# A decoder in four layers: maxima of narrow cross-attention in half products, and grouped-query attention in overlapped slots

## The chip, the cores and the metric

One core of a Trainium2 chip runs the whole program in one launch. The metric is the device time in microseconds (us) of one execution; less is better.

## The reference

A pre-norm decoder of four layers on x of 16 sequences x 100 tokens x 128 channels with a context of 16 x 1444 x 64. Each sublayer adds to x. Two sublayers of layer 1 matter here:

- cross-attention (stage L1_cross): 16 heads of 8 channels, softmax over 1444 context positions, with biases and an output projection;
- the first half of the sublayer named ffn (stage L1_gqa): on z = layernorm(x), y = z + attention(rmsnorm(z)) with 16 query heads and 4 key and value heads of 8 channels (each key head serves four query heads), rotary embedding of queries and keys, a causal mask and an output projection. The experts that follow (stage L1_experts) read y.

## The kernel before

Every sublayer is a stage (`Stage`) that runs after the one before it; inside a stage each engine has its own hand-written instruction list, and semaphores order them. Names in the profile: L_cross stands for all four cross-attention stages (told apart by line: L2xxx of the narrow one, `cross_narrow_stage`), L_self for self-attention (two stages), L_gqa for `gqa_stage`. The order of work is the order in which these lists are written.

**Narrow cross** (`cross_narrow_stage`). Sixteen sequences one after the other, each in N = 12 chunks of 128 context positions. In chunk n TensorE makes transposed scores of all heads in four lanes of 32 rows (`scoresT`, L2332) and subtracts each query's maximum by a product with one row (L2335), ScalarE takes exponentials (L2453), and TensorE multiplies the chunk before with the values (`attend`, L2345). `scoresT` of chunk n waits for the exponentials of chunk n-1, since there is one set of banks. The maxima come one sequence ahead from FP16 products (`scores`, L2320): the 1600 query-head rows in TILES = 13 tiles of 128, times three cuts of the 1444 keys, are PIECES = 39 products of 128 rows, each reduced by VectorE (`maximum`, L2219) from one of two banks; product j waits for the reduction of j-2. PLACES says in which chunk and at which of three places in it (after scoresT, after the job, after attend) each piece stands. Chunks 2 to 9 also hold one of eight jobs that prepare the sequence after the next (`job`: turning x, queries, keys in three cuts L2304, values in three parts L2309), chunk 0 the output projection, chunk 10 the turning of the maxima (`turn_maxima`). Then VectorE copies them (`take_maxima`), SP stores them with two DMAs, waits, and loads them as a row for the next sequence (`load_maxima`, L2125 to L2128); the next sequence's first scoresT waits for that. POOL multiplies the queries with a table of heads (`prepare_q`, L2179, 128x1600).

**Grouped-query** (`gqa_stage`, helper class `Attention`). Four groups of U = 4 sequences, in a hardware loop. Ahead of each group, in series: layernorm of X into Z, mean square, scaling (VectorE with POOL's power), transposes, one product with all weights, copies, rotation on rows (L3090 to L3095), copies of the keys for every head, transposes of queries and keys. Then eight halves (8 heads of one sequence each): POOL sets the queries of 16 heads apart with zeros (L3056), TensorE makes 8 small score products over 128 rows (L744), VectorE adds the mask (L778), takes the maximum (L782), subtracts (L785), ScalarE exponentiates (L807), VectorE sums (L793), TensorE turns the probabilities (L753), ScalarE copies them (L813), TensorE multiplies with the values (L763), VectorE weighs (L802), TensorE turns (L3155) and projects (L3160), VectorE adds to Z (L3119).

**Self-attention** (`self_attention_stage`) is not touched but is built as the new stage is: SLOTS = 32 slots in one unrolled list. In slot N TensorE turns the probabilities of slot N-3 (`turn`), in odd slots projects (`project_out`, L1053, waiting for ScalarE's copy L1165 of the attended values), makes scores of N (L1066), makes keys of the next group, and attends N-3 (L1079); VectorE does maximum (L957), two subtractions (L960), the sum of slot N-1 (L965) and its reciprocal; POOL scales the probabilities (L924) and then masks them (L926); ScalarE copies turned probabilities, exponentiates (L1162), and copies attended values in even slots.

## Time and profile before

| | us |
|---|---|
| median of three runs | 5204.15 |
| the three runs | 5194.81, 5204.15, 5228.36 |
| the profiled execution | 5214.44 |
| its span | 5212.7 |
| narrow cross in it | 764.8 |
| grouped-query stage in it | 300.1 |

The profile is of one execution; its span is the time from the first to the last instruction. PE is TensorE, PEld its weight load, DVE is VectorE, ACT is ScalarE, POOL is GpSimd, SP starts DMAs. The granted clock is the share of TensorE's full 2.4 GHz that it was given, over a stretch. In timelines the times of several equal instructions of an engine are merged (x8), and what stands in brackets is idle time before and what ended it.

### The profile page before, as it was taken

What the parts mean: (1) busy time and instruction counts of PE and PEld (TensorE: products, weight loads), DVE (VectorE), ACT (ScalarE), POOL (GpSimd) and SP (SyncE); (2) the same over time, 40 slices, a digit from 0 to 9 for tenths busy, and PEclk for the clock granted to TensorE, in tenths of its full rate; (3) what the DMA queues carried; (4) which work ended last, traced back from release to release, by engine and by line L of the source; (5) the groups of instructions that cost most, each with busy time, mean ns of one, the idle gap of its engine ahead of it and who ended that gap; (6) DMA issues with size and microseconds to landing.
All of it is one profiled execution on the core that took longest, in us unless ns stands there. A gap on an engine that the chain in (4) does not pass through costs nothing. (4 is left out here: it accounts for less than half of the span.)

```text
span 5212.7 us, 75062 instructions
## 1 busy us (share of the span) xinstructions
PE 4142.1 (79%) x25244; PEld 2236.7 (43%) x25244; DVE 2922.5 (56%) x7156; ACT 1712.3 (33%) x2523; POOL 973.6 (19%) x868
## 2 busy tenths in 40 slices
PE   5668699999977579999967777883568799999962
PEld 2234344444445434444456655542234344444431
DVE  5566565566545546656456544336446566565646
ACT  0034244444432125545511210221144244444420
POOL 1246222222200121111011000000026222222100
PEclk8789699999988769999966877785679699999985
DMA  1000000000000110000000000220000000000000
GB/s 37 0 5 1 22 7 7 9 6 9 3 22 0 16 14 10 11 11 10 5 19 0 3 2 0 49 48 1 16 7 1 22 7 7 8 6 9 3 7 6
DMA packets 112820, 55.80 MB, mean 11 GB/s; under 512 B 102686, under 2 KB 108254, under 8 KB 111710
## 3 DMA queue, kind: packets, MB, share of 16 engines
q1 hardware_dynamic: 112606, 53.12, 4.3%
q8 instruction: 114, 1.87, 0.1%
q14 instruction: 100, 0.82, 0.1%
...
## 5 line engine op out<-in xcount | busy, mean ns | idle before, releaser
L1707 DVE TENSOR_REDUCE L_cross_score_max_parts<-L_cross_scores 128x1 f32<-128x512 f32 (+1 forms) x1344 | 815.1, 652 | 523.4 <-PE L_cross_scores L1853 515.1
L1966 ACT ACTIVATE L_cross_expsT<-L_cross_scoresT 128x800 f32<-128x800 f32 x768 | 608.6, 835 | 732.6 <-PE L_cross_scoresT L1868 732.4
L1868 PE MATMUL L_cross_scoresT<-L_cross_q,L_cross_keys 64*128 64x400 f32 x3072 | 617.1, 511 | 21.9 <-DMA L_cross_q<-L_cross_max_by_tile 21.9
L1877 PE MATMUL L_cross_attended<-L_cross_expsT,L_cross_z 128*64 128x400 f32 x3072 | 601.5, 513 | 0.0
L2219 DVE TENSOR_REDUCE L_cross_score_max_parts<-L_cross_scores 128x1 f32<-128x512 f32 (+1 forms) x624 | 391.4, 654 | 255.2 <-PE L_cross_scores L2320 252.2
L1853 PE MATMUL L_cross_scores<-L_cross_keys_half,L_cross_q_half 64*128 64x512 f16 (+1 forms) x1344 | 341.3, 379 | 44.1 <-DVE L_cross_score_max_parts L1707 36.8
L2453 ACT ACTIVATE L_cross_expsT<-L_cross_scoresT 128x800 f32<-128x800 f32 x352 | 275.5, 834 | 304.8 <-PE L_cross_scoresT L2335 304.8
L1868 PEld LDWEIGHTS L_cross_scoresT<-L_cross_q,L_cross_keys 64*128 64x128 f32 x3072 | 284.9, 189 | 162.1 <-issue 47.9
L1853 PEld LDWEIGHTS L_cross_scores<-L_cross_keys_half,L_cross_q_half 64*128 64x128 f16 x1344 | 92.2, 93 | 453.7 <-DVE L_cross_score_max_parts L1707 320.9
L1877 PEld LDWEIGHTS L_cross_attended<-L_cross_expsT,L_cross_z 128*64 128x64 f32 x3072 | 186.7, 136 | 226.5 <-issue 185.4
L2320 PE MATMUL L_cross_scores<-L_cross_keys_half,L_cross_q_half 128*128 128x512 f16 (+1 forms) x624 | 221.1, 394 | 4.5 <-DVE L_cross_score_max_parts L2219 3.7
L2332 PE MATMUL L_cross_scoresT<-L_cross_q,L_cross_keys 32*128 32x400 f32 x1536 | 187.1, 557 | 34.0 <-DMA L_cross_max_row<-L_cross_max_flat 21.8
L174 POOL TENSOR_TENSOR L_cross_x_norm_rstd<-L_cross_x_norm_var_eps,_cross_x_norm_minus_half 100x1 f32<-100x1 f32 x48 | 26.9, 559 | 959.9 <-DVE L_cross_x_norm_var_eps L147 959.9
L2345 PE MATMUL L_cross_attended<-L_cross_expsT,L_cross_v 128*17 128x200 f32 x2816 | 154.7, 338 | 0.0
L2320 PEld LDWEIGHTS L_cross_scores<-L_cross_keys_half,L_cross_q_half 128*128 128x128 f16 x624 | 54.2, 97 | 202.6 <-DVE L_cross_score_max_parts L2219 166.0
L1665 POOL TENSOR_TENSOR L_cross_q_half<-L_cross_q,const 128x400 f16<-128x400 f32 x64 | 54.5, 854 | 407.0 <-ACT L_cross_q L1957 407.0
L926 POOL TENSOR_TENSOR L_self_probs<-L_self_probs,const 100x800 f32<-100x800 f32 x64 | 122.6, 1916 | 9.7 <-issue 0.9
L924 POOL TENSOR_TENSOR L_self_probs<-L_self_probs,L_self_prob_inv 100x800 f32<-100x800 f32 x64 | 98.9, 1545 | 122.9 <-DVE L_self_prob_inv L967 122.7
L1667 POOL TENSOR_TENSOR L_cross_keys_half<-L_cross_keys,const 128x512 f16<-128x512 f32 x96 | 99.8, 1041 | 115.6 <-ACT L_cross_keys L1959 115.6
L957 DVE TENSOR_REDUCE L_self_score_max<-L_self_scores 100x8 f32<-100x800 f32 x64 | 63.2, 988 | 80.3 <-PE L_self_scores L1066 80.3
L1066 PE MATMUL L_self_scores<-L_self_keys,L_self_xT 128*100 128x400 f32 x256 | 106.4, 542 | 0.0
L3644 PE MATMUL L_bits_bank<-const,L_bits_h 100*128 100x100 f32 x128 | 25.5, 380 | 100.8 <-DVE L_bits_h L3550 100.8
...
## 6 DMA issues: line engine op xcount, KB each, us to landing
...
```

The source lines that it names most:

```text
L926: nc.gpsimd.tensor_tensor(p[b][:, :, :], p[b][:, :, :], mask, ALU.mult).then_inc(probs_ready.sem, 1)
L1066: last = nc.tensor.matmul(s_ps[N % 2][0:T, b, 0:4 * T], xT[g % 2][:, 0, tokens(n // 2)], keys[g % 2][:, h:h + 4, tokens(n // 2)], start=Tr ...
L1707: nc.vector.tensor_reduce(top3[:, at, k:k + 1], s_ps[s][:, 0:width], AX.X, ALU.max).then_inc(s_read.sem, 1)
L1853: nc.tensor.matmul(s_ps[s][:, 0:width], q16[i][on, tile_cut(tile)], keys16[i][on, PIECES[k]], start=True, stop=True).then_inc(s_made.sem, 1)
L1868: last = nc.tensor.matmul(t_ps[n % 2][:, s, 0:GROUP], keys[i][on, c * 128:(c + 1) * 128], q[i][on, f * GROUP:(f + 1) * GROUP], start=True, ...
L1877: last = nc.tensor.matmul(o_ps[64 * s:64 * s + 64, 0:GROUP], z[i][:, c, 0, :], p[n % 4][:, s, :], start=(c == 0), stop=(c == STEPS_UNIT - 1))
L1966: nc.scalar.activation(p[n % 4][:, :, :], t_ps[n % 2][:, :, 0:GROUP], ACT.Exp, scale=scale).then_inc(exp_done.sem, 1)
L2219: nc.vector.tensor_reduce(top3[:, t, k:k + 1], s_ps[j % 2][:, 0:width], AX.X, ALU.max).then_inc(s_read.sem, 1)
L2320: nc.tensor.matmul(s_ps[j % 2][:, 0:width], queries, keys16[i % 2][:, CUTS[k]], start=True, stop=True).then_inc(s_made.sem, 1)
L2332: nc.tensor.matmul(t_ps[:, r, 0:BLOCK], keys[i % 3][lane(r), n * 128:(n + 1) * 128], q[i % 3][lane(r), :, :].rearrange("p a t -> p (a t)") ...
L2345: last = nc.tensor.matmul(o_ps[32 * r:32 * r + PAIR_ROWS, two], v[i % 3][:, n, 2 * r + t, :], exps(i, n)[:, r, two], start=(n == 0 and t = ...
L2453: last = nc.scalar.activation(dst[0:m, 2 * half:2 * half + 2, :], t_ps[0:m, 2 * half:2 * half + 2, 0:BLOCK], ACT.Exp, scale=scale)
```

## The change

Narrow cross: the maxima come from two products of 64 rows for each piece, over the first eight heads (partitions 0 to 63) and the last eight (64 to 127), each into its own bank and with its own reduction. 800 columns of queries, padded to 896, make 7 tiles, so there are 21 pairs; the places are two a chunk and three in chunk 9. One store of the maxima for two.

Grouped-query: 32 unrolled slots as in self-attention, the next group's preparation spread over slots 0 to 6. Queries and keys are projected as columns, together with a version with the halves of each head swapped (the weights are packed so), and the rotation is two products with tables and an addition on columns. The keys of four heads that share a key head are set apart in a strip of 32 rows (`kz`), so one product of 400 columns makes scores of four heads; the mask is added by a product of an identity and a mask in BF16. The values have 32 columns for each key head. Layernorm and scaling of rows are on ScalarE; POOL scales probabilities.

```diff
-    TILES = -(-H * T // 128)
...
-    PART = PIECES + 1
-
-    PLACES = [(c, place) for c in range(TURN_STEP) for place in (0, 1, 2, 2)][:PIECES]
+    HALF_TILES = -(-H * T // 256)
+    PADDED = HALF_TILES * 128
+    PIECES = 3 * HALF_TILES
+    PART = 2 * PIECES + 1
+
+    PLACES = [(c, place) for c in range(TURN_STEP) for place in ((0, 2) if c < TURN_STEP - 1 else (0, 1, 2))]
...
-        q16 = [st.sb(f"q_half{i}", [128, H, T], FP16) for i in range(2)]
+        q16 = [st.sb(f"q_half{i}", [128, PADDED], FP16) for i in range(2)]
...
-                sp.dma_start(max_flat[:, 0:whole].rearrange("a (n x) -> (a n) x", x=128), max_of_tile[0:TILES - 1, :]).then_inc(max_stored.sem, 16)
-                sp.dma_start(max_flat[:, whole:H * T], max_of_tile[TILES - 1:TILES, 128 - rest:128]).then_inc(max_stored.sem, 16)
-                sp.wait_ge(max_stored.sem, max_stored.at(b, 31))
-                sp.dma_start(max_row[i % 2][0:128:32, :], max_flat.rearrange("a (r x) -> (a r) x", r=4)).then_inc(max_loaded.sem, 16)
+                sp.dma_start(max_flat.rearrange("s (n x) -> (s n) x", x=128), max_of_tile[:, :]).then_inc(max_stored.sem, 16)
+                sp.wait_ge(max_stored.sem, max_stored.at(b, 15))
+                sp.dma_start(max_row[i % 2][0:128:32, :], max_flat[:, 0:H * T // 2].rearrange("s (r x) -> s r x", r=2)).then_inc(max_loaded.sem, 16)
...
-                nc.gpsimd.tensor_tensor(q16[i % 2][:, :, :], qs[:, :].unsqueeze(1).to_broadcast([128, H, T]), all_heads, ALU.mult).then_inc(job_done.sem, 1)
+                nc.gpsimd.tensor_tensor(q16[i % 2][:, 0:H // 2 * T].rearrange("p (h t) -> p h t", t=T), qs[:, :].unsqueeze(1).to_broadcast([128, H // 2, T]),
...
+                for s in range(2):
+                    dve.wait_ge(s_made.sem, s_made.at(b, 2 * j + s))
+                    at = HALF_TILES * s + t
+                    nc.vector.tensor_reduce(top3[:, at, k:k + 1], s_ps[s][:, 0:width], AX.X, ALU.max).then_inc(s_read.sem, 1)
...
-                if j >= 2:
-                    pe.wait_ge(s_read.sem, s_read.at(b, j - 2))
-                elif j == 0 and not first:
-                    pe.wait_ge(s_read.sem, s_read.at(b, -1))
                 width = CUTS[k].stop - CUTS[k].start
-                queries = q16[i % 2][:, :, :].rearrange("p h t -> p (h t)")[:, cut]
-                nc.tensor.matmul(s_ps[j % 2][:, 0:width], queries, keys16[i % 2][:, CUTS[k]], start=True, stop=True).then_inc(s_made.sem, 1)
+                for s in range(2):
+                    if j >= 1:
+                        pe.wait_ge(s_read.sem, s_read.at(b, 2 * (j - 1) + s))
+                    elif s == 0 and not first:
+                        pe.wait_ge(s_read.sem, s_read.at(b, -1))
+                    on = slice(64 * s, 64 * s + 64)
+                    nc.tensor.matmul(s_ps[s][:, 0:width], q16[i % 2][on, cut], keys16[i % 2][on, CUTS[k]], start=True, stop=True).then_inc(s_made.sem, 1)
...
-                if j % 4 == 3 and j // 4 < JOBS:
-                    start_job(JOBS + j // 4)
+                if j % 2 == 1 and j // 2 < JOBS:
+                    start_job(JOBS + j // 2)
...
+    swapped = lambda a: a.reshape(C, -1, 2, DH8 // 2)[:, :, ::-1].reshape(C, -1)
+    wq = w[p + "wq"]
...
+    return [("g1", w[p + "g1"][:, None]), ("wq", wq), ("wq_swapped", swapped(wq)), ("wk", wk), ("wk_swapped", swapped(wk)), ("wv", w[p + "wv"]),
+            ("wo", wo.reshape(128, WAYS * C))]
...
+    SLOTS, LATER = GROUPS * HALVES, 3
+
+    NORM_AT, APPLY_AT, SQUARES_AT, SCALE_AT, TURN_AT, Q_AT, K_AT, V_AT = 0, 1, 2, 3, 4, 5, 6, 6
...
+        identity16, mask16 = st.sb("identity_half", [T, T], BF16), st.sb("mask_half", [T, WAYS, T], BF16)
...
+        kT = [st.sb(f"kT{b}", [128, TOK]) for b in range(2)]
+        swapped = st.sb("halves_swapped", [128, TOK])
+        kz = [st.sb(f"keys_apart{b}", [128, WAYS, T]) for b in range(2)]
+        v = [st.sb(f"v{b}", [T, U, KV_HEADS, STRIP]) for b in range(2)]
...
+            nc.gpsimd.memset(minus_one[:, :], -1.0)
+            for vv in v:
+                nc.gpsimd.memset(vv[:, :, :, :], 0.0)
...
-                    nc.gpsimd.tensor_tensor(qz[u % 2][:, :, :], qT[:, u * T:(u + 1) * T].unsqueeze(1).to_broadcast([128, HEADS8, T]),
-                                            heads.unsqueeze(2).to_broadcast([128, HEADS8, T]), ALU.mult).then_inc(qz_ready.sem, 1)
...
+            nc.gpsimd.tensor_tensor(mask16[:, :, :], future.unsqueeze(1).to_broadcast([T, WAYS, T]), core.ones[0:T, 0:T].unsqueeze(1).to_broadcast([T, WAYS, T]),
+                                    ALU.mult).then_inc(tables_ready.sem, 1)
...
+                nc.gpsimd.tensor_tensor(norm.rstd[:, :], norm.var[:, :], norm.half[:, :], ALU.pow)
...
+            def set_apart(M):
+                if M % U == 0:
...
+                own = kT[M // U % 2][:, tokens(M % U)].unsqueeze(1).to_broadcast([128, WAYS, T])
+                nc.gpsimd.tensor_tensor(kz[M % 2][:, :, :], own, heads, ALU.mult).then_inc(kz_ready.sem, 1)
...
+            for N in range(SLOTS + 1):
+                g, n = N // HALVES, N % HALVES
+                if N % 2 == 0 and N // 2 + 1 < NB and n != HALVES - 2:
+                    set_apart(N // 2 + 1)
+                if N >= 1:
+                    b = (N - 1) % 4
+                    pool.wait_ge(summed.sem, summed.at(0, N - 1))
+                    nc.gpsimd.tensor_tensor(p[b][:, :, :], p[b][:, :, :], inv[:, b, :].unsqueeze(2).to_broadcast([T, 8, T]), ALU.mult).then_inc(probs_ready.sem, 1)
+                if g + 1 < GROUPS:
+                    if n == NORM_AT:
+                        scales(g + 1)
+                    elif n == SQUARES_AT:
+                        norm.power(pool, g + 1, 1)
+                    elif n == HALVES - 1:
+                        set_apart(N // 2 + 1)
...
+                nc.vector.tensor_tensor(by_member(dst[:, :]), by_member(t_ps[:, 0, 0:TOK]), cos, ALU.mult)
+                nc.vector.tensor_tensor(by_member(swapped[:, :]), by_member(t_ps[:, 1, 0:TOK]), sin, ALU.mult)
...
+                nc.vector.tensor_tensor(dst[:, :], dst[:, :], swapped[:, :], ALU.add).then_inc(ready.sem, 1)
...
+                dve.wait_ge(scores_made.sem, scores_made.at(0, N))
+                nc.vector.tensor_reduce(top[:, N % 4, :], src, AX.X, ALU.max)
...
+                for b in range(2):
+                    last = nc.vector.tensor_tensor(dst[:, b], src[:, b], top[:, N % 4, b * 4:b * 4 + 4].unsqueeze(2).to_broadcast([T, 4, T]), ALU.subtract)
+                last.then_inc(shifted.sem, 1)
...
+                nc.vector.tensor_reduce(total[:, N % 4, :], p[N % 4][:, :, :], AX.X, ALU.add)
...
+                nc.vector.reciprocal(inv[:, N % 4, :], total[:, N % 4, :]).then_inc(summed.sem, 1)
...
+            for N in range(SLOTS + LATER + 1):
+                g, n = N // HALVES, N % HALVES
+                if leaving(N) is not None:
+                    finish(leaving(N))
+                if N < SLOTS:
+                    soften(N)
+                if 1 <= N <= SLOTS:
+                    add_up(N - 1)
+                if g + 1 < GROUPS:
+                    if n == NORM_AT:
+                        statistics(g + 1)
+                    elif n == SQUARES_AT:
+                        squares(g + 1)
+                    elif n == Q_AT:
+                        rotate(g + 1, q_made, qT[(g + 1) % 2], qT_ready)
+                    elif n == K_AT:
+                        rotate(g + 1, k_made, kT[(g + 1) % 2], kT_ready)
...
+            def turn(N):
+                m, before = N - LATER, (N - 1) % HALVES
+                pe.wait_ge(probs_ready.sem, probs_ready.at(0, m))
+                if before in (Q_AT, K_AT) and N - 1 < SLOTS - HALVES:
+                    ready = qT_ready if before == Q_AT else kT_ready
+                    pe.wait_ge(ready.sem, ready.at((N - 1) // HALVES + 1))
+                elif m >= 1:
...
+                for h in range(8):
+                    last = nc.tensor.transpose(t_ps[0:T, h // 4, h % 4 * T:(h % 4 + 1) * T], p[m % 4][:, h, :], core.identity[0:T, 0:T])
+                last.then_inc(pT_made.sem, 1)
...
+                pe.wait_ge(oT_ready.sem, oT_ready.at(0, m))
+                if N < SLOTS - HALVES and n == TURN_AT + 1:
+                    pe.wait_ge(xT_ready.sem, xT_ready.at(N // HALVES + 1))
...
+                for a in range(WAYS):
+                    last = nc.tensor.matmul(out_ps[0:T, 0:C], oT[:, a, :], wo[:, a, :], start=(a == 0), stop=(a == WAYS - 1))
+                last.then_inc(out_made.sem, 1)
...
+            def scores(N):
+                g, n = N // HALVES, N % HALVES
+                u = n // 2
+                if N >= 2:
+                    pe.wait_ge(shifted.sem, shifted.at(0, N - 2))
+                if n % 2 == 0:
+                    pe.wait_ge(kz_ready.sem, kz_ready.at(0, N // 2))
+                if n == 0:
+                    pe.wait_ge(qT_ready.sem, qT_ready.at(g))
+                for b in range(2):
+                    r = 2 * (n % 2) + b
+                    nc.tensor.matmul(s_ps[N % 2][0:T, b, 0:4 * T], qT[g % 2][lane(r), tokens(u)], kz[N // 2 % 2][lane(r), :, :].rearrange("p a t -> p (a t)"),
+                                     start=True, stop=False)
+                for b in range(2):
+                    last = nc.tensor.matmul(s_ps[N % 2][0:T, b, 0:4 * T], identity16[:, :], mask16[:, :, :].rearrange("p a t -> p (a t)"), start=False, stop=True)
+                last.then_inc(scores_made.sem, 1)
...
+            def attend(m):
+                g, u = m // HALVES, m % HALVES // 2
+                pe.wait_ge(pT_ready.sem, pT_ready.at(0, m))
...
+                for b in range(2):
+                    r = 2 * (m % 2) + b
+                    last = nc.tensor.matmul(o_ps[lane(r), 0:4 * T], v[g % 2][:, u, r, :], pT[:, 4 * b:4 * b + 4, :].rearrange("p h t -> p (h t)"), start=True, stop=True)
+                last.then_inc(attended.sem, 1)
...
+                if g + 1 < GROUPS and n in (Q_AT, K_AT):
...
+                        pe.wait_ge(xT_ready.sem, xT_ready.at(g + 1))
+                        project_pair(g + 1, ("wq", "wq_swapped"), q_made)
+                    else:
+                        project_pair(g + 1, ("wk", "wk_swapped"), k_made)
...
+                    if n == TURN_AT:
+                        turn_x(g + 1)
+                    else:
+                        project_values(g + 1)
...
+            def apply(g):
+                act.wait_ge(norm.rstd_ready.sem, norm.rstd_ready.at(g, 0))
+                for u in range(U):
+                    last = nc.scalar.activation(member(Z, g, u), member(X, g, u), ACT.Identity, scale=norm.rstd[:, u:u + 1], bias=offset[:, u:u + 1])
+                last.then_inc(z_ready.sem, 1)
...
+                nc.scalar.activation(xT[:, :], out_ps[:, 0:TOK], ACT.Copy, scale=w("g1")).then_inc(xT_ready.sem, 1)
...
+            for N in range(SLOTS + LATER):
+                g, n, m = N // HALVES, N % HALVES, N - LATER
+                if m >= 0:
+                    act.wait_ge(pT_made.sem, pT_made.at(0, m))
+                    nc.scalar.copy(pT[:, :, :].rearrange("p (b h) t -> p b (h t)", b=2), t_ps[0:T, :, 0:4 * T]).then_inc(pT_ready.sem, 1)
+                if N < SLOTS:
+                    act.wait_ge(shifted.sem, shifted.at(0, N))
+                    nc.scalar.activation(p[N % 4][:, :, :], p[N % 4][:, :, :], ACT.Exp, scale=DH8 ** -0.5).then_inc(exp_done.sem, 1)
+                if m >= 0 and m % 2 == 1:
+                    act.wait_ge(attended.sem, attended.at(0, m))
+                    nc.scalar.copy(oT[:, :, :], o_ps[:, 0:4 * T].rearrange("p (a t) -> p a t", a=WAYS)).then_inc(oT_ready.sem, 1)
+                if g + 1 < GROUPS:
+                    if n == APPLY_AT:
+                        apply(g + 1)
+                    elif n == SCALE_AT:
+                        scale_rows(g + 1)
+                    elif n == TURN_AT:
+                        copy_x(g + 1)
+                    elif n == V_AT:
+                        copy_values(g + 1)
...
+            ("rope_cos_turned", np.tile(np.cos(angle).T, (HEADS8, 1))),
```

## Rows read from the trace of the kernel before

**Rows 1.** Windows by stage: us, busy of each engine (instructions), granted clock, DMA share, GB/s
```profile
1856.00:2620.80 764.80, 717.78 (x6836) 320.23 (x6836) 432.13 (x770) 365.96 (x544) 117.57 (x111) 0.94 0.04 10
...
2620.80:2920.90 300.10, 206.10 (x1408) 191.87 (x1408) 196.36 (x424) 55.24 (x80) 54.01 (x26) 0.64 0.02 8
...
2580.00:2600.00 20.00, 14.00 (x204) 5.76 (x204) 0.77 (x1) 11.38 (x15) 0.00 (x0) 1.00 0.01 2
...
500.00:540.00 40.00, 26.42 (x226) 18.11 (x224) 17.42 (x30) 11.05 (x15) 20.28 (x12) 0.71 0.00 1
```

**Rows 2.** Timeline of TensorE, one chunk of narrow cross: start us, us, engine line
```profile
2239.62 0.95 PE L2332 MATMUL L_cross_scoresT<-L_cross_q,L_cross_keys 32*128 32x400 f32 x8
...
2240.68 0.35 PE L2320 MATMUL L_cross_scores<-L_cross_keys_half,L_cross_q_half 128*128 128x420 f16 x1
...
2240.96 1.12 PE L2304 MATMUL L_cross_misc<-L_cross_ctxT,weights 64*128 64x512 f32 x2
...
2243.14 0.57 PE L2320 MATMUL L_cross_scores<-L_cross_keys_half,L_cross_q_half 128*128 128x512 f16 x2
...
2243.64 0.62 PE L2332 MATMUL L_cross_scoresT<-L_cross_q,L_cross_keys 32*128 32x400 f32 x4
```

**Rows 3.** Timeline, two chunks of the last sequence of narrow cross
```profile
2602.06 0.95 PE L2332 MATMUL L_cross_scoresT<-L_cross_q,L_cross_keys 32*128 32x400 f32 x8 [0.86 <-ACT L_cross_expsT L2453]
...
2604.85 0.95 PE L2332 MATMUL L_cross_scoresT<-L_cross_q,L_cross_keys 32*128 32x400 f32 x8 [0.86 <-ACT L_cross_expsT L2453]
```

**Rows 4.** Timeline, a pair of half products in the other cross-attention
```profile
4402.43 0.39 PE L1853 MATMUL L_cross_scores<-L_cross_keys_half,L_cross_q_half 64*128 64x512 f16 x2
...
4402.66 1.51 PE L1868 MATMUL L_cross_scoresT<-L_cross_q,L_cross_keys 64*128 64x400 f32 x8
...
4402.85 1.29 DVE L1707 TENSOR_REDUCE L_cross_score_max_parts<-L_cross_scores 128x1 f32<-128x512 f32 x2 [0.20 <-PE L_cross_scores L1853]
```

**Rows 5.** Tile view of the stored maxima: ns min/median/max
```profile
L2126 SPq DMA_DIRECT2D L_cross_max_flat<-L_cross_max_by_tile x16: 249/249/254, 1911.0 to 2573.6; - x16
```

**Rows 6.** Tile views, grouped-query stage: first and last start us
```profile
L142 DVE BATCH_NORM_STATS2 L_gqa_norm_stats<-X x16: 275/276/295, 2620.9 to 2840.3; 100x6 f32 x12, 100x6 f32<-100x128 f32 x4
...
L744 PE MATMUL L_gqa_scores<-L_gqa_kT,L_gqa_qz x512: 250/374/488, 2644.0 to 2903.9; 128*100 128x100 f32 x171
```

**Rows 7.** Timeline, a slot of self-attention from one maximum to the next
```profile
448.69 0.99 DVE L957 TENSOR_REDUCE L_self_score_max<-L_self_scores 100x8 f32<-100x800 f32 x1 [1.27 <-PE L_self_scores L1066]
...
450.85 0.87 ACT L1162 ACTIVATE L_self_probs<-L_self_probs 100x800 f32<-100x800 f32 x1
...
451.10 0.89 PE L1039 MATMUL L_self_turned<-const,L_self_probs 100*100 100x100 f32 x8 [0.69 <-POOL L_self_probs L926]
...
451.63 0.47 ACT L1165 COPY L_self_oT<-L_self_attended 128x400 f32<-128x400 f32 x1
...
452.16 1.12 PE L1053 MATMUL L_self_out_ps<-weights,L_self_oT 128*100 128x128 f32 x8 [0.16 <-ACT L_self_oT L1165]
...
453.11 1.51 PE L1066 MATMUL L_self_scores<-L_self_keys,L_self_xT 128*100 128x400 f32 x4
...
454.72 0.99 DVE L957 TENSOR_REDUCE L_self_score_max<-L_self_scores 100x8 f32<-100x800 f32 x1 [1.12 <-PE L_self_scores L1066]
```

**Rows 8.** Timeline, VectorE of self-attention, two maxima with no idle time between
```profile
512.92 0.99 DVE L957 TENSOR_REDUCE L_self_score_max<-L_self_scores 100x8 f32<-100x800 f32 x1 [1.12 <-PE L_self_scores L1066]
...
516.13 0.97 DVE L957 TENSOR_REDUCE L_self_score_max<-L_self_scores 100x8 f32<-100x800 f32 x1
```

**Rows 9.** Tile view of self-attention's probabilities: ns min/median/max
```profile
L924 POOL TENSOR_TENSOR L_self_probs<-L_self_probs,L_self_prob_inv x64: 1521/1524/1864, 353.4 to 4051.5; 100x800 f32<-100x800 f32 x64
...
L960 DVE TENSOR_TENSOR L_self_probs<-L_self_scores,L_self_score_max x128: 564/570/576, 347.6 to 4046.2; 100x400 f32<-100x400 f32 x128
```

**Rows 10.** Source view of the subtraction in grouped-query attention
```profile
L785 DVE TENSOR_TENSOR L_gqa_probs<-L_gqa_probs,L_gqa_score_max x64: 561/575/3232, 2649.2 to 2907.2; 100x400 f32<-100x400 f32 x64
```

**Rows 11.** Tile view of Z: rows scaled on ScalarE
```profile
L1121 ACT ACTIVATE Z<-X,L_self_minus_mean_rstd,L_self_norm_rstd x32: 478/480/524, 307.1 to 3919.8; 100x128 f32<-100x128 f32 x32
```

292 lines of the change are left out of this document (154 added, 138 removed).

## Prediction

> **What bounds the kernel now.** Two stages are changed, so I read them apart. First the windows by stage [rows 1]: narrow cross takes 764.8 us, TensorE busy for 717.8, its granted clock 0.94 (nearly always the upper level, 2.4 GHz); grouped-query attention takes 300.1 us, TensorE busy 206, VectorE 196, POOL 54, clock 0.64, so mostly the lower level, 1.2 GHz. The first stage is bound by TensorE, the second by no engine: it is a chain of short steps.
>
> Then TensorE's timeline of one narrow-cross chunk with a job in it [rows 2]. From one transposed score product (2239.62) to the next (2243.64) are 4.02 us, nearly all work. A piece of scores takes the line from 2240.68 to 2240.96, 0.28 us; two, with the wait for a maximum between, take 0.50 at the end. The floor of a chunk stands in the last sequence, which has neither scores nor jobs [rows 3]: 2.79 us, set by the exponentials. A job chunk is 1.2 us above it, and that is what the change can reach.
>
> Then the grouped-query stage: its first statistics start at 2620.9, its first score product at 2644.0 [rows 6]. In these 23 us one engine at a time works, and they come before each of four groups. What the stage becomes is the scheme that self-attention already has here, so the slots of that stage are my model [rows 7 to 9].
>
> **Narrow cross, part by part.** A piece was one product over 128 rows; it becomes two over 64, one per half of the heads. The other cross-attention has that form, and there a pair holds TensorE from 4402.43 to 4402.66, 0.23 us [rows 4]: the halves run beside each other. Four pieces in a job chunk (0.28 + 0.28 + 0.50 = 1.06, the fourth taken like the first) become two pairs (0.46): 0.6 us less. Five chunks of a sequence are of this form: 3.0 us. Chunk 0, with the output projection in the job's place, gives 0.5. Chunks 1 to 3 have no long job and are near the floor; two pairs mean four maxima of 0.65 us [rows 4], 2.6 us of VectorE in a chunk of some 3, and the second half of a later pair waits for the reduction of the earlier: 0.1 each, 0.3. Chunk 9 gets three pairs for three pieces: nothing. At the end one of two stores of the maxima leaves SP's queue, 0.25 us of issue [rows 5], ahead of the load for which the next sequence waits. Sum 4.05 us; 14 sequences have both scores and jobs beside them: 57 us. The query product on POOL, halved, and the zeroing lie beside TensorE's first jobs: nothing. Three more reductions a sequence (42 for 39) are 2 us on a VectorE busy 432 of 765 us [rows 1]: hidden, but for chunks 1 to 3 as counted. Bounds: 28 us, if only job chunks gain and a third is lost to waits; 72, if chunks 1 to 3 and 9 gain 0.3 each.
>
> A rule speaks against this part. In [rows 4] the pair is followed after 0.23 us by products that also have 64 rows. The Trainium skill (TensorEngine Tiling (Array Packing), Key Properties) says that a change of tiling mode drains the engine. By it a pair set between products of 32 and of 128 rows, as here, would pay a drain on each side that the row doesn't show; a piece pays it today too, so by the rule the sum moves only if such a drain is longer, and no row shows that.
>
> **Grouped-query attention, part by part.** *Prologue.* The same links as today (statistics, root, rows, squares, root, rows, turning, projections, rotation, keys set apart): the scaling of rows moves to ScalarE (eight of 0.48 us [rows 11]), two pairs of 400-column products and two rotations stand for small transposes and copies. I take 25 us to the first maximum for today's 23 and a product, and it is paid once, not four times.
>
> *A slot.* The mask goes from VectorE to a product; a slot is maximum, two subtractions, sum, reciprocal, as in self-attention, which takes 3.21 us with no idle time (512.92 to 516.13 [rows 8]). Even slots can have that pace; there are 32 slots.
>
> *Into an odd slot.* TensorE does the output projection ahead of the scores, and it waits for ScalarE's copy, which stands behind the slot's exponentials. [Rows 7] show this chain whole: maximum 448.69, exponentials 450.85, copy 451.63, projection 452.16, scores 453.11, next maximum 454.72, 6.03 us. The projection stays as it is (four products); the scores, 1.61 us, become two products in lanes of 32 rows and two mask products. Lane products and short ones together hold the line for 1.06 us in narrow cross (2239.62 to 2240.68 [rows 2]); here the mask's two are whole ones: 1.25. So 6.03 - 0.36 = 5.65.
>
> *Slots that prepare the next group*, at full clock: 0 to 1 (statistics, in the slack) 5.65; 1 to 2, 3.2; 2 to 3, where ScalarE is late by four rows of 0.48, 6.2; 3 to 4, 3.2; 4 to 5, where the projection waits for the turned rows that ScalarE copies after the exponentials, 6.9. The rotation of the queries ends slot 5 and TensorE may not turn probabilities before it: 3.2 + the rotation (two like [rows 9]'s subtraction at 0.57, an addition at 0.58 [rows 10]; 1.75) + eight transposes 0.9 [rows 7] + scores 1.25 + 0.1 = 7.2. The keys' rotation likewise, with a projection of 0.95: 8.2. Out of slot 7 the keys are set apart behind POOL's scaling: 3.2 + 1.52 [rows 9] + some 0.85 + 1.25 + 0.2 = 7.0. Sum 47.4 a group, three times 142; the last group 32 (four of 5.65, three of 3.2); the end from the last maximum to the last addition 11; the first slots have no projection, 4 to 5 less. With the prologue 206 us at full clock.
>
> *The clock.* At 1.2 GHz an odd slot is longer by 1.1 (scores) and 0.9 (projection); with the other links about 14 us a group, 8 in the last, 3 at the end: 258 us. Which is it? The closest row is self-attention's last quarter, the same slots with no keys to project: clock 0.71, TensorE busy 26.4 of 40 us [rows 1]. I get some 33 busy of 47, much the same. Half and half gives 232, a gain of 68 us; bounds 42 and 94.
>
> *Port of POOL and VectorE.* A subtraction with both inputs in SBUF took up to 3232 ns for a usual 575 [rows 10]; from PSUM it never took more than 576, with POOL at work most of the time [rows 9]. The new one reads PSUM; the rotation's addition reads SBUF twice and starts when POOL's scaling has some 0.4 us left, six times: 2 us, within the sum. The Trainium skill (SBUF — State Buffer, Who interferes with whom) states it as a lock held for the whole instruction; by it each of these additions could wait for all of a scaling, 9 us instead of 2. The trace agrees that such a wait exists.
>
> Elsewhere: wider tables and weights (about 0.1 and 0.4 MB) load beside other work; the table may push the start by up to 0.5 us, taken as nothing.
>
> **Sum.** The profiled execution took 5214.4 us; 5214.4 - 57 - 68 = 5089. It lay 10 us above the median of 5204.15, so on that footing the forecast is **5079 us**, 2.4% less. About 1% is what a measurement of this kernel tells from no change.
>
> **Rivals.** *A. The grouped-query stage stays at 1.2 GHz*: 258 us there. For it: the stage has 0.64 today and every slot has waits. Against: 0.71 in the model's rows. 5204 - 57 - 42 = 5105. *B. Maxima bind narrow cross*: if each pair waits for its halves' reductions also in job chunks, these give 0.2 for 0.6 and the rest nothing: about 18 us; 5204 - 18 - 68 = 5118. For it: VectorE does four reductions, 2.6 us, in a chunk. Against: a job chunk has 3.4. *C. The halves and lanes do not run beside each other*, so the change doesn't do what it says: 42 half products for 39 whole ones at 0.3 are 14 us more in 15 sequences, and lane scores 0.7 longer in odd slots cost 12 to 15: 5204 + 14 - 54 = 5164, within 1%. Against: [rows 4]. *D. Slower: the clock falls in narrow cross.* With fewer columns TensorE waits for exponentials in more chunks; at 1.2 GHz its some 36 us of work in a sequence become 72, about 30 us more. The gains of 125 us are gone from four sequences in 15 on, and with eight it is 5204 - 125 + 240 = 5319. For it: 0.64 in the stage behind it. Against: in the last sequences TensorE was busy only 14 of 20 us, and the clock was 1.00 [rows 1].
>
> **How the numbers follow.** Forecast 0.62, A 0.16, B 0.10, C 0.07, D 0.05. The grouped-query stage at full clock (94) with narrow cross at 66 gives 5044, and 10 of scatter between runs 5034; at the other end 35 and 42 give 5127, with some scatter 5135. From 5034 to 5135 holds the forecast, A and B. Faster by over 1%: forecast, A, B and part of C, 0.90; within 1%: most of C and mild forms of D, 0.06; slower: 0.04.
>
> **What would show it.** Narrow cross near 708 us, with job chunks of 3.4 us and the clock above 0.9; half products in pairs starting within 0.05 us of each other. Grouped-query near 232: a first maximum at 25 us, even slots 3.2, odd 5.7 (7.6 at the lower clock), the gaps before slots 6, 7 and 8 at 7 to 8, ScalarE's exponentials ahead of the projection in every odd slot. Wrong would be: a stage above 260 (a link that I left out), POOL rather than ScalarE before the projection, or a narrow cross where TensorE waits for maxima in job chunks.

## The result, and the profile after

The changed kernel takes 5158.27 us (median of four runs, 5142.90 to 5163.53) against 5214.18 for the kernel before in the same comparison: a ratio of 0.989, with a 95% interval from 0.9847 to 0.9934. The forecast was 5079 us with a range of 5034 to 5135. The direction was right; the gain, 56 us, is less than half of the 125 that the prediction summed up. The forecast started from a median of 5204.15 for the kernel before; from there the measured gain leads to 5148, which is outside the range too.

The profiled execution took 5163.53 us, its span is 5161.7, 51.0 less than before. I cut both spans at the first statistics of each stage. What lies ahead of narrow cross, unchanged, took 6.1 us more (1863.1 for 1857.0). Narrow cross took 740.8 for 763.8, 23 less where 57 were forecast; grouped-query attention 266.9 for 300.3, 33 less where 68 were; all that follows 0.5 less. Both parts fell short by half or more.

The two stages in the windows of the kernel after (us; busy time and instructions of PE, PEld, DVE, ACT, POOL; granted clock, DMA share, GB/s), to be held against [rows 1]:

```profile
1863.10:2603.90 740.80, 688.31 (x6882) 318.06 (x6880) 451.22 (x818) 366.29 (x544) 96.32 (x109) 0.93 0.04 11
2603.90:2870.80 266.90, 221.51 (x784) 106.11 (x784) 132.18 (x277) 72.80 (x121) 73.76 (x71) 0.56 0.03 9
```

In narrow cross TensorE is busy for 29 us less than before and VectorE for 19 more. In the second line the granted clock is 0.56, lower than before, and TensorE, which was busy for 206 of 300 us, now is for 221 of 267, with 784 products for 1408. One chunk with a job, from the timeline of narrow cross (the counterpart of [rows 2]):

```profile
2235.86 0.39 PE L2325 MATMUL L_cross_scores<-L_cross_keys_half,L_cross_q_half 64*128 64x512 f16 x2
...
2236.18 0.95 PE L2337 MATMUL L_cross_scoresT<-L_cross_q,L_cross_keys 32*128 32x400 f32 x8
2236.29 1.29 DVE L2223 TENSOR_REDUCE L_cross_score_max_parts<-L_cross_scores 128x1 f32<-128x512 f32 x2 [1.12 <-PE L_cross_scores L2325]
...
2237.24 0.78 PE L2325 MATMUL L_cross_scores<-L_cross_keys_half,L_cross_q_half 64*128 64x512 f16 x2
...
2237.72 1.12 PE L2308 MATMUL L_cross_misc<-L_cross_ctxT,weights 64*128 64x512 f32 x2
...
2239.57 0.35 PE L2325 MATMUL L_cross_scores<-L_cross_keys_half,L_cross_q_half 64*128 64x420 f16 x2
...
2239.85 0.95 PE L2337 MATMUL L_cross_scoresT<-L_cross_q,L_cross_keys 32*128 32x400 f32 x8
```

From scoresT (2236.18) to scoresT (2239.85) it is 3.67 us for 4.02. The pair at 2239.57 holds TensorE for 0.28 us. The pair at 2237.24 holds it until the job starts at 2237.72, 0.48: VectorE reduces the two halves of the pair before until 2236.29 + 1.29 = 2237.58, and only then may the second bank be written again. Chunk 9, with three pairs:

```profile
2250.64 0.95 PE L2337 MATMUL L_cross_scoresT<-L_cross_q,L_cross_keys 32*128 32x400 f32 x8
...
2253.18 0.68 PE L2325 MATMUL L_cross_scores<-L_cross_keys_half,L_cross_q_half 64*128 64x512 f16 x2
...
2253.60 2.47 DVE L2223 TENSOR_REDUCE L_cross_score_max_parts<-L_cross_scores 128x1 f32<-128x512 f32 x4 [0.19 <-PE L_cross_scores L2325]
...
2253.78 0.87 PE L2350 MATMUL L_cross_attended<-L_cross_expsT,L_cross_v 128*17 128x200 f32 x16
...
2254.59 0.71 PE L2325 MATMUL L_cross_scores<-L_cross_keys_half,L_cross_q_half 64*128 64x420 f16 x2
...
2255.23 0.95 PE L2337 MATMUL L_cross_scoresT<-L_cross_q,L_cross_keys 32*128 32x400 f32 x8
```

It takes 4.59 us (3.98 before). VectorE's reductions follow each other nearly without idle time (four from 2253.60 on, 0.19 us idle before them), and the last two pairs hold TensorE for 0.60 and 0.64 us (2253.18 to 2253.78, 2254.59 to 2255.23).

An odd and an even slot of grouped-query attention, from the timeline (maximum to maximum):

```profile
2743.83 0.99 DVE L3159 TENSOR_REDUCE L_gqa_score_max<-L_gqa_scores 100x8 f32<-100x800 f32 x1 [5.12 <-PE L_gqa_scores L3269]
...
2745.99 0.87 ACT L3349 ACTIVATE L_gqa_probs<-L_gqa_probs 100x800 f32<-100x800 f32 x1 [6.82 <-DVE L_gqa_probs L3162]
2746.76 0.47 ACT L3352 COPY L_gqa_oT<-L_gqa_attended 128x400 f32<-128x400 f32 x1
...
2747.29 2.03 PE L3252 MATMUL L_gqa_out_ps<-weights,L_gqa_oT 128*100 128x128 f32 x8 [0.58 <-ACT L_gqa_oT L3352]
...
2749.25 1.66 PE L3266 MATMUL L_gqa_scores<-L_gqa_keys_apart,L_gqa_qT 32*100 32x400 f32 x4
...
2751.85 0.99 DVE L3159 TENSOR_REDUCE L_gqa_score_max<-L_gqa_scores 100x8 f32<-100x800 f32 x1 [2.21 <-PE L_gqa_scores L3269]
...
2753.16 1.57 PE L3236 MATMUL L_gqa_turned<-const,L_gqa_probs 100*100 100x100 f32 x8
...
2754.66 1.66 PE L3266 MATMUL L_gqa_scores<-L_gqa_keys_apart,L_gqa_qT 32*100 32x400 f32 x4
...
2756.24 0.91 PE L3269 MATMUL L_gqa_scores<-L_gqa_mask_half,L_gqa_identity_half 100*100 100x400 bf16 x2
...
2757.17 1.55 PE L3281 MATMUL L_gqa_attended<-L_gqa_probsT,L_gqa_v 100*32 100x400 f32 x4
2757.26 0.99 DVE L3159 TENSOR_REDUCE L_gqa_score_max<-L_gqa_scores 100x8 f32<-100x800 f32 x1 [2.12 <-PE L_gqa_scores L3269]
```

The odd slot takes 8.02 us, the even one 5.41. The projection at 2747.29 waits for ScalarE's copy behind the exponentials, as forecast. In the even slot TensorE has no wait at all: turning (from 2753.16), scores, mask and values stand one behind the other, 1.50, 1.58, 0.93 and about 1.5 us, which makes the slot.

### The profile page after: what moved, and what is told of

Same layout as the page of the kernel before. It is cut to its first block and busy times, and to the rows that moved or that the text cites. A ratio compares the mean times of both kernels' runs of the same rounds, so it can differ in the third digit from the quotient of the medians.

```text
span 5161.7 us, 73567 instructions
## 1 busy us (share of the span) xinstructions
PE 4133.4 (80%) x24668; PEld 2151.3 (42%) x24668; DVE 2878.9 (56%) x7056; ACT 1730.3 (34%) x2563; POOL 972.8 (19%) x915
## 5 line engine op out<-in xcount | busy, mean ns | idle before, releaser
L1707 DVE TENSOR_REDUCE L_cross_score_max_parts<-L_cross_scores 128x1 f32<-128x512 f32 (+1 forms) x1344 | 814.9, 652 | 527.3 <-PE L_cross_scores L1853 518.8
L2223 DVE TENSOR_REDUCE L_cross_score_max_parts<-L_cross_scores 128x1 f32<-128x512 f32 (+1 forms) x672 | 409.9, 652 | 215.9 <-PE L_cross_scores L2325 210.0
L1853 PE MATMUL L_cross_scores<-L_cross_keys_half,L_cross_q_half 64*128 64x512 f16 (+1 forms) x1344 | 341.8, 381 | 44.0 <-DVE L_cross_score_max_parts L1707 36.7
L1853 PEld LDWEIGHTS L_cross_scores<-L_cross_keys_half,L_cross_q_half 64*128 64x128 f16 x1344 | 92.0, 94 | 454.8 <-DVE L_cross_score_max_parts L1707 316.8
L2325 PE MATMUL L_cross_scores<-L_cross_keys_half,L_cross_q_half 64*128 64x512 f16 (+1 forms) x672 | 194.8, 396 | 11.4 <-DVE L_cross_score_max_parts L2223 9.5
L2325 PEld LDWEIGHTS L_cross_scores<-L_cross_keys_half,L_cross_q_half 64*128 64x128 f16 x672 | 51.6, 94 | 195.7 <-DVE L_cross_score_max_parts L2223 148.2
L3832 PE MATMUL L_bits_bank<-const,L_bits_h 100*128 100x100 f32 x128 | 25.5, 380 | 100.2 <-DVE L_bits_h L3738 100.2
```

What stands on the lines that cost most here:

```text
L1707: nc.vector.tensor_reduce(top3[:, at, k:k + 1], s_ps[s][:, 0:width], AX.X, ALU.max).then_inc(s_read.sem, 1)
L1853: nc.tensor.matmul(s_ps[s][:, 0:width], q16[i][on, tile_cut(tile)], keys16[i][on, PIECES[k]], start=True, stop=True).then_inc(s_made.sem, 1)
L2223: nc.vector.tensor_reduce(top3[:, at, k:k + 1], s_ps[s][:, 0:width], AX.X, ALU.max).then_inc(s_read.sem, 1)
L2325: nc.tensor.matmul(s_ps[s][:, 0:width], q16[i % 2][on, cut], keys16[i % 2][on, CUTS[k]], start=True, stop=True).then_inc(s_made.sem, 1)
```

## The experiments

The lengths of chunks below are those of the fifth sequence, from one scoresT to the next in each kernel's timeline:

| chunk | 0 | 1 | 2 | 3 | 4 | 5 | 6 | 7 | 8 | 9 | 10 | 11 | sum |
|---|---|---|---|---|---|---|---|---|---|---|---|---|---|
| before | 4.26 | 3.05 | 2.98 | 3.15 | 4.05 | 4.02 | 3.90 | 4.08 | 4.05 | 3.98 | 2.92 | 2.99 | 43.4 |
| after | 3.94 | 2.91 | 3.10 | 3.15 | 3.67 | 3.67 | 3.36 | 3.73 | 3.70 | 4.58 | 2.92 | 2.99 | 41.7 |
| half maxima | 3.94 | 2.86 | 2.86 | 2.90 | 3.32 | 3.31 | 3.21 | 3.35 | 3.34 | 3.90 | 2.91 | 3.03 | 38.9 |
| third pair early | 4.86 | 3.14 | 2.98 | 3.24 | 3.62 | 3.70 | 3.52 | 3.54 | 3.74 | 3.81 | 2.92 | 2.87 | 41.9 |
| pair in attend | 5.32 | 3.61 | 3.38 | 3.57 | 3.60 | 3.45 | 3.57 | 3.60 | 3.48 | 3.59 | 2.91 | 2.85 | 42.9 |
| pairs early | 3.58 | 3.14 | 2.97 | 3.25 | 3.61 | 3.71 | 3.51 | 3.55 | 3.74 | 3.81 | 2.91 | 3.15 | 40.9 |

**Narrow cross alone** (`gqa_stage` as before, the rest as after).

> Narrow cross as changed, grouped-query attention as before. Theory 1 (the parts are independent): narrow cross takes 741 us as in the profile after, grouped-query attention 300 us as before, so about 24 us of 5204 are gained, a ratio near 0.995. Theory 2 (the 24 us are an accident of disturbed sequences): narrow cross lands above 755 us and the ratio at 1.00.

Measured: ratio 0.9927, interval 0.9909 to 0.9945. The stages in its windows:

```profile
1862.40:2597.20 734.80, 682.11 (x6881) 316.54 (x6880) 451.57 (x819) 366.10 (x544) 96.19 (x108) 0.94 0.04 10
2597.20:2902.10 304.90, 210.06 (x1408) 196.21 (x1408) 196.66 (x425) 55.48 (x81) 54.21 (x26) 0.62 0.02 8
```

Narrow cross takes 734.8 us. In seven further profiles in which that stage is as in the kernel after it took 729.9 to 733.6. The 740.8 of the profile after is the highest: three of its sequences met a late load of the maxima and took 44.6 to 49.0 us, and the others have fewer or shorter waits of this kind. By single profiles the part gains 23 to 34 us. The profile before had four such sequences itself. Without them a sequence goes from 43.4 to 41.6 us (the fifth has this length in the profiles with narrow cross as after, but for the 41.7 of the profile after), and 14 times 1.8 us are 25. The gain is real; the ratio says 38 with 9 on either side. Grouped-query attention stays near 300.

**Maxima over half the columns.**

```diff
-                    nc.vector.tensor_reduce(top3[:, at, k:k + 1], s_ps[s][:, 0:width], AX.X, ALU.max)
+                    nc.vector.tensor_reduce(top3[:, at, k:k + 1], s_ps[s][:, 0:width // 2], AX.X, ALU.max)
```

> Kernel after, where the maxima of narrow cross are taken over the first half of each bank's columns (the other half of the keys is left out of the maxima), so each of the 42 reductions of a sequence is about 0.27 us shorter. Theory waits for maxima: job chunks go from 3.67 to 3.4 us, chunk 9 from 4.58 to some 3.7, an undisturbed sequence from 41.6 to some 39.3. Rival, the half products themselves are dearer between products of 32 and 128 rows: chunks 4 to 9 stay within 0.1 us of 3.67, 3.67, 3.36, 3.74, 3.70 and 4.58.

```profile
1861.90:2545.80 683.90, 629.60 (x6881) 300.69 (x6880) 285.60 (x819) 365.80 (x544) 96.38 (x109) 0.95 0.05 11
```

```profile
2122.82 0.39 PE L2325 MATMUL L_cross_scores<-L_cross_keys_half,L_cross_q_half 64*128 64x512 f16 x2
...
2123.14 0.95 PE L2337 MATMUL L_cross_scoresT<-L_cross_q,L_cross_keys 32*128 32x400 f32 x8
...
2124.20 0.39 PE L2325 MATMUL L_cross_scores<-L_cross_keys_half,L_cross_q_half 64*128 64x512 f16 x2
...
2124.43 1.02 PE L2308 MATMUL L_cross_misc<-L_cross_ctxT,weights 64*128 64x512 f32 x2
...
2126.46 0.95 PE L2337 MATMUL L_cross_scoresT<-L_cross_q,L_cross_keys 32*128 32x400 f32 x8
```

The first line is its window of narrow cross, the others a chunk of its timeline. Job chunks take 3.21 to 3.35 us, a little less than the forecast had (3.4), and the stage 683.9. TensorE does the same products; only the reductions are shorter, and the maxima leave out half of the keys. So the halves do run beside each other, and what was missing is wait for VectorE: 2.8 us in a sequence. The pair at 2124.20, followed by products of 64 rows, holds TensorE for 0.23 us. The pair at 2122.82, which has the products of 32 rows behind it, holds it for 0.32. The Trainium skill (TensorEngine Tiling (Array Packing), Key Properties) has such a change of mode drain the engine; between these two pairs the trace has at most 0.09 us for it.

**The third pair in chunk 0, and a pair inside attend.**

```diff
-    PLACES = [... for place in ((0, 2) if c < TURN_STEP - 1 else (0, 1, 2))]
+    PLACES = [... for place in ((0, 2) if c > 0 else (0, 1, 2))]
```

> Kernel after, with the third pair of chunk 9 of narrow cross moved to chunk 0 (the output projection stands there); two pairs in every other chunk. Theory waits for maxima: chunk 9 goes from 4.58 to some 3.7 us, since it holds four reductions for six; chunk 0, 3.94 now, becomes about 4.3, since VectorE's six reductions need 3.9; a sequence gains 0.5 us, the stage 7. Rival, chunk 9 is long for another reason (its long job): it stays above 4.3, and chunk 0 gets longer by 0.3 to 0.6.

Chunk 9 falls to 3.81, but chunk 0 grows to 4.86, by 0.92 for the 0.36 expected. The timeline of its chunk 0 shows the reason, since here the two halves of a pair lie apart:

```profile
2089.02 0.35 PE L2325 MATMUL L_cross_scores<-L_cross_keys_half,L_cross_q_half 64*128 64x420 f16 x1
2089.61 0.35 PE L2325 MATMUL L_cross_scores<-L_cross_keys_half,L_cross_q_half 64*128 64x420 f16 x1 [0.25 <-DVE L_cross_score_max_parts L2223]
2089.89 0.95 PE L2337 MATMUL L_cross_scoresT<-L_cross_q,L_cross_keys 32*128 32x400 f32 x8
```

The second half waits for a reduction and holds TensorE until scoresT at 2089.89. The sequence takes 41.9 us and the stage 739.0, where a gain of 0.5 and 7 was expected: a miss. Three pairs in one chunk cost at least as much in chunk 0 as in chunk 9.

> As the run before, and the second pair of each chunk stands in the middle of the products with the values (after their first eight), not behind them, so that the two pairs of a chunk are spaced more evenly. Theory waits for maxima: job chunks go from 3.67 to 3.4 us, a sequence from 41.6 to 39.5 with the moved third pair, the stage from some 735 to 705. Rival, the price is in the change between products of 64 rows and others, which now stand in one more place: job chunks stay at 3.67 or get longer.

```diff
                 for t in range(2):
+                    if t == 1:
+                        for j in pieces:
+                            scores(b + 1, i + 1, j, False)
```

A miss: the sequence is 42.9 us, longer than 41.7, and the stage 755.5. Job chunks settle at 3.45 to 3.6 and the chunks without a job rise to the same length (3.61, 3.38, 3.57 for 2.91, 3.10, 3.15). In chunk 1 both halves of the second pair wait for reductions, here the first:

```profile
2057.47 0.39 PE L2325 MATMUL L_cross_scores<-L_cross_keys_half,L_cross_q_half 64*128 64x512 f16 x1 [0.32 <-DVE L_cross_score_max_parts L2223]
```

A pair every 1.7 us or more is what VectorE's 1.29 and the 0.4 until a half product can be read allow, and now the chunks without a job have that pace too. That bunched pairs overlap with the exponentials there is my reading; the waits and the price are measured. The rival of the expectation has a share: a half of the products with the values holds TensorE for 0.46 us in this run (2068.03 to 2068.49), while both together held it for 0.80 in the run with half maxima (2122.02 to 2122.82). So the break in the middle costs some 0.12 us a chunk, and no run separates the two over a sequence.

**Two pairs made a chunk 11 early.**

```diff
+    PLACES = [(-1, 0), (-1, 2)] + [(c, place) for c in range(TURN_STEP) for place in (0, 2)][1:]
```

> Kernel after with the first two of the 21 pairs of maxima made one chunk 11 earlier, in the sequence before, where TensorE waits for the stored maxima anyway; chunk 0 then has one pair, chunk 9 two. Theory waits for maxima: chunk 9 from 4.58 to 3.8, chunk 0 from 3.94 to 3.6, chunk 11 from 2.87 to 3.2, a sequence from 41.6 to 40.7, the stage 12 us shorter. If the pairs in chunk 11 delay the next sequence's first products by as much as they free elsewhere: a sequence stays at 41.3 to 41.9.

A sequence takes 40.9 us, chunk 9 3.81, chunk 0 3.58, chunk 11 3.15, all as expected. The stage takes 725.1, 5 to 9 us less than in the seven profiles with the pairs late; 12 were expected.

**Idle products ahead of the slots, and in them.** Each is a product of the identity with 112 of its columns into the unread end of a bank that TensorE is about to write.

```diff
+            fill(50, s_ps[0][:, 0, :])
             turn_x(0)
...
+                fill(5, out_ps)
+                pe.wait_ge(oT_ready.sem, oT_ready.at(0, m))
```

> Kernel after, with 79 idle products (128 rows, 112 columns, results never read) in TensorE's waits ahead of the first slot of grouped-query attention only. Clock theory (the stage is long because TensorE runs at 1.2 GHz, where its own work of a slot, 5.4 us, exceeds VectorE's 3.2): the first slots run at 2.4 GHz; if the clock then holds by itself, the stage takes some 215 to 230 us; if it falls again in the slots, it takes 255 to 262 and the later slots are again 8.0 and 5.4. Links theory (other links make the slots long): even where the granted clock is 1.00 the slots keep 8.0 and 5.4.

```profile
2595.30:2860.70 265.40, 230.86 (x942) 120.23 (x942) 132.17 (x276) 72.58 (x121) 73.67 (x71) 0.62 0.03 9
2599.00:2622.50 23.50, 22.60 (x175) 19.26 (x176) 7.14 (x21) 4.00 (x11) 2.88 (x4) 1.00 0.15 64
2622.70:2649.50 26.80, 22.02 (x74) 10.07 (x70) 17.66 (x42) 10.11 (x19) 10.09 (x10) 0.50 0.00 1
```

The stage hardly moves (265.4). The clock was at full level from 4 us into the stage, all through what lies ahead of the slots, and at half from just after the first maximum (2620.1). Groups 2 and 3 took 61.1 and 63.9 us, the last 48.3 with slots of 8.0 and 5.4 as before. A full clock at the start doesn't last.

> As the run before, with idle products also in the slots' waits: five ahead of the wait for the copied attended values in odd slots, two in even ones, eight at the changes of group and ahead of turning in slots 6 and 7. They are extra work of TensorE. Clock theory: the granted clock goes above 0.85, odd slots 5.7 to 6.2, even ones 3.2 to 3.6, the stage 215 to 235 us. If the clock stays at the lower level, the fillers cost: odd slots 9.4, even ones 6.2, the stage 295 to 305 us. Links theory: the clock may rise, and the slots stay near 8.0 and 5.4.

```profile
2589.30:2831.70 242.40, 209.48 (x1290) 136.63 (x1290) 132.22 (x277) 72.35 (x121) 73.79 (x71) 0.87 0.03 11
```

Clock 0.87, 242.4 us, a ratio of 0.9828 (0.9791 to 0.9865), with 506 products more in the count of the windows. In the last group even slots take 3.40 us and odd ones 6.0 (the first, partly at half clock, 6.8), against 5.40 and 8.02. The clock theory holds: no link of VectorE, ScalarE or POOL was changed. The stage is above the 215 to 235 expected, since part of the first group and every change of group were at half clock, and the fillers cost 0.2 to 0.4 a slot.

**Without the mask products.**

> Kernel after, without the mask products (the causal mask is left out). Clock theory (at 1.2 GHz TensorE's own work sets every slot): each slot is shorter by the two products' 0.85 us, even ones 4.55, odd ones 7.2, the stage 240 for 267 if the clock stays. Links theory (VectorE and ScalarE set the slots, and TensorE's work is hidden): the slots get shorter by 0.4 us or less.

```profile
2787.20 0.99 DVE L3159 TENSOR_REDUCE L_gqa_score_max<-L_gqa_scores 100x8 f32<-100x800 f32 x1 [1.38 <-PE L_gqa_scores L3266]
...
2791.77 0.99 DVE L3159 TENSOR_REDUCE L_gqa_score_max<-L_gqa_scores 100x8 f32<-100x800 f32 x1 [1.28 <-PE L_gqa_scores L3266]
...
2798.95 0.99 DVE L3159 TENSOR_REDUCE L_gqa_score_max<-L_gqa_scores 100x8 f32<-100x800 f32 x1 [1.38 <-PE L_gqa_scores L3266]
```

The causal mask is left out here. The maxima of its last group: even slot 4.57, odd slot 7.18 us, each 0.84 less than in the kernel after, close to the 0.9 us that the two products hold the line there. The stage takes 241.0. So at the lower clock TensorE's own work sets the slot, product for product.

**The copy ahead of the exponentials** (the two blocks of ScalarE's list change places).

> Kernel after, where ScalarE copies the attended values of grouped-query attention ahead of the slot's exponentials, not behind them. Theory (an odd slot is 0.5 us of wait above TensorE's own work, and this wait is for the copy): odd slots go from 8.02 to 7.5 us at the lower clock, even ones stay 5.40; 16 slots give 8 us, the stage 259 for 267. If the wait were for something else: no change. If less waiting also brings the clock back, the stage falls further, to 225 to 240.

```profile
2589.80:2831.20 241.40, 186.33 (x784) 94.14 (x784) 131.49 (x276) 73.59 (x121) 73.71 (x71) 0.70 0.03 10
2783.60:2817.00 33.40, 29.65 (x160) 16.09 (x160) 22.84 (x39) 13.17 (x18) 12.28 (x9) 0.84 0.00 0
```

```profile
2812.10 0.97 DVE L3159 TENSOR_REDUCE L_gqa_score_max<-L_gqa_scores 100x8 f32<-100x800 f32 x1
...
2813.59 0.49 ACT L3349 COPY L_gqa_oT<-L_gqa_attended 128x400 f32<-128x400 f32 x1 [0.97 <-PE L_gqa_attended L3281]
...
2814.23 0.87 ACT L3352 ACTIVATE L_gqa_probs<-L_gqa_probs 100x800 f32<-100x800 f32 x1
...
2814.57 1.04 PE L3252 MATMUL L_gqa_out_ps<-weights,L_gqa_oT 128*100 128x128 f32 x8
...
2815.54 0.92 PE L3266 MATMUL L_gqa_scores<-L_gqa_keys_apart,L_gqa_qT 32*100 32x400 f32 x4
...
2817.03 0.99 DVE L3159 TENSOR_REDUCE L_gqa_score_max<-L_gqa_scores 100x8 f32<-100x800 f32 x1 [1.10 <-PE L_gqa_scores L3269]
```

The stage takes 241.4 us, 25.5 less, where the wait alone was worth 8. The granted clock is 0.70 in the stage and 0.84 in its last group, which takes 33.4 us for 48.3: even slots 3.21, odd ones 5.75, 6.54, 6.55 and 4.93. In the timeline the copy (2813.59) now comes before the exponentials (2814.23), and the projection starts without a wait. Less wait brought the clock back in places, as the last clause of the expectation had it, and the stage ends just above its 225 to 240.

> Kernel after with the copy of the attended values ahead of the exponentials and idle products in the waits ahead of the first slot, none in the slots. The run with the copy moved alone took 241.4 us in the stage, with its clock at half for much of groups 1 to 3. If the clock that the stage starts with matters, it stays up longer and the stage takes 225 to 236; if the slots alone decide it, only the ahead part counts and the stage is within 4 us of 241.

242.3 us: the second branch. The slots alone decide.

> As the run before, with idle products in the slots too, where TensorE waits: four ahead of the wait for the turned probabilities in even slots, eight at the changes of group and ahead of turning in slots 6 and 7. Clock theory with the forecast's model of the slots: granted clock above 0.85, even slots 3.2 to 3.4, odd ones 4.9 to 5.3 (no wait for the copy), the stage 205 to 222 us. If idle products cost more than the clock gives: above 235.

```profile
2591.90:2815.20 223.30, 192.92 (x1214) 127.34 (x1214) 131.26 (x277) 72.61 (x121) 73.65 (x71) 0.90 0.03 11
2770.20:2802.20 32.00, 30.62 (x192) 18.01 (x192) 22.86 (x40) 13.06 (x18) 12.28 (x9) 0.92 0.00 1
```

223.3 us, clock 0.90. The last group takes 32.0 us, even slots 3.21, odd ones 5.00 but for the first, 7.36, which lies partly at half clock; the two groups before it 50.8 and 51.5. The stage is still 17 us above the 206 of the prediction's model at full clock.

**All together, and twice more.**

> The kernel after with all that helped: the two pairs made early in narrow cross, the copy ahead of the exponentials and idle products in the waits of grouped-query attention. If the parts are independent: narrow cross 716 to 726 us, grouped-query attention 219 to 226, together some 55 us less than in the profile after (741 and 267), so a median of 5090 to 5112 and a ratio to the kernel before of 0.977 to 0.982. If the clock in one stage depends on the other's work: grouped-query attention back above 235.

Measured 5105.98 us, ratio 0.9812 (0.979 to 0.9835).

```profile
1860.40:2582.30 721.90, 679.65 (x6881) 311.88 (x6881) 449.94 (x818) 367.59 (x544) 96.07 (x108) 0.94 0.04 11
2582.30:2822.90 240.60, 214.70 (x1214) 137.98 (x1214) 131.59 (x277) 72.76 (x121) 73.71 (x71) 0.81 0.03 11
2765.40:2808.50 43.10, 42.64 (x192) 23.98 (x193) 23.06 (x40) 12.98 (x18) 12.28 (x9) 0.63 0.00 1
```

Narrow cross came out as expected. Grouped-query attention took 240.6 us, the second branch, with the instructions that had taken 223.3: in its last group, 43.1 us for 32.0, the clock was at half for 34 us and the slots 8.8 and 5.40. Not all of the profile's gain lies in the two stages: all that follows, which no run changes, took 2274.8 us here, 2291.0 in the profile after and 2278.2 to 2291.9 in the other profiles, so 16 of the 64 us between this span and that of the profile after come from there.

> The same kernel as the run with idle products everywhere and the copy first (223 us in the stage in one profile; the same code behind a changed narrow cross took 241). If that difference is the clock's scatter: this profile lands between 220 and 245, and the runs scatter by 15 us or more. If it comes from the stage before: the profile is again 220 to 227, and the runs lie within 10 us of each other; ratio 0.977 to 0.982.

222.8 us again in its profile, with narrow cross as in the kernel after; runs from 5104.58 to 5119.04, ratio 0.9818 (0.9796 to 0.9841). One profile speaks for the stage before, the 14 us between the runs for scatter; this stays open.

> The kernel after with the copy ahead of the exponentials and the two pairs made early, without any idle product. Single profiles gave 241 us for grouped-query attention with the copy moved and 725 for narrow cross with the pairs early. If those hold: narrow cross 720 to 728, grouped-query attention 238 to 245, a ratio of 0.979 to 0.984, as with idle products within the intervals. If the copy's 25 us were a lucky stretch of the clock (the wait alone is worth 8): 255 to 260 in the stage, a ratio of 0.984 to 0.988.

241.3 and 726.5 us, ratio 0.9832 (0.9811 to 0.9853), runs within 7 us. The copy's gain is no accident: its slots repeat those of the run with the copy alone within 0.15 us. Without a single idle product this version beats the changed kernel by 30 (from the ratios) to 40 us (from the medians); idle products add some 10, within the intervals.

## Why the prediction was wrong

**The clock of grouped-query attention is the step that failed.** The prediction took self-attention's last quarter as "the closest row", clock 0.71 with TensorE busy 26.4 of 40 us, found "some 33 busy of 47, much the same", and took half and half of 206 and 258 us. The windows of the second and the last group after:

```profile
2680.00:2743.80 63.80, 57.43 (x198) 27.65 (x198) 33.30 (x69) 18.02 (x30) 17.81 (x16) 0.53 0.00 1
2806.50:2854.80 48.30, 45.97 (x160) 21.40 (x160) 23.15 (x40) 12.68 (x18) 12.28 (x9) 0.50 0.00 0
```

The share is not 33 of 47 but 57 of 64, since at the lower clock the same products take up to twice as long (the scores of a slot 1.66 us at 2754.66, 0.92 at 2815.54 in the run with the copy first), and the clock was 0.53 and 0.50. A busy share is itself a result of the clock and can't be used to forecast it. Rival A (the stage stays at 1.2 GHz, 0.16, 5105 us) is what happened in this stage, and with 266.9 us the stage passed the 260 that the prediction had named as a sign of being wrong. Its 258 us was 9 too low, and nearly all of that is one term: "8 in the last" group. Even slots were left at VectorE's 3.2 us at either clock, but at half clock TensorE's 5.4 stand above them. The last group took 48.3 us for 32 + 8 (2806.51 to 2854.79), the end 16.0 for 14.

The model of the slots at full clock was near. The slots of the second group with idle products and the copy first, from 1 to 2 on, are 3.2, 6.2, 3.2, 7.0, 7.7, 8.6 and 7.6 for 3.2, 6.2, 3.2, 6.9, 7.2, 8.2 and 7.0 (the first, after a stretch at half clock, 7.3 for 5.65). In the forecast's own order, with the copy behind the exponentials and idle products in the waits, odd slots of the last group are 6.0 and even ones 3.40 for 5.65 and 3.2, but the groups before it take 54.7 and 55.0 us for 47.4, idle products and stretches at half clock included. With the copy first the last group takes 32.0 us for 32, but that is luck: three odd slots are 0.65 shorter than forecast, since they don't wait for the copy, and the first is 1.7 longer. The first maximum came after 22.5 us in the profile after, not 25, and ScalarE's exponentials stood ahead of the projection in every odd slot.

**Narrow cross: the mechanism was right, its size was not.** The terms of a sequence, forecast and measured (DMA: chunk 11): five job chunks 3.0 and 2.0; chunk 0 0.5 and 0.32; chunks 1 to 3 0.3 and 0.0; chunk 9 0 and -0.60; the DMA 0.25 and about 0.1. Sum 4.05 and 1.8. The failed step is that four pieces in a job chunk "become two pairs (0.46)": the pairs hold TensorE for 0.48 and 0.28 us, because a whole piece had a second bank while its neighbour was reduced, and a pair takes both. The wait was named for chunks 1 to 3 ("the second half of a later pair waits for the reduction of the earlier") but priced at nothing where the chunk is longer than VectorE's 2.6 us. That sum says nothing of the spacing: 1.4 us from the pair at the end of one chunk to the pair in the next, and 1.7 needed. Chunk 9, taken as "three pairs for three pieces: nothing", has 3.9 us of reductions in 4.0. A narrow cross in which TensorE waits for maxima in job chunks was the prediction's other sign of being wrong, and it came. Rival B (0.10) was nearest in its cause, and its 18 us for the stage nearest in size.

**The others.** Rival C fell: the halves run beside each other (0.23 us a pair), and so do the lanes (the two score products of the slot shown in the run with the copy first take 0.92 us, self-attention's two whole ones 1.51 [rows 7]). Rival D fell: the clock in narrow cross is 0.93 for 0.94. A and B together, 5204 - 18 - 42 = 5144, were never summed. They are not exclusive, and both came in the main. Each was given its time with the other part whole, and the end of the range put beside A's 42 a gain of 35 in narrow cross, which B's 18 contradicts.
